# Second attention: who begins the transfers of the turned probabilities, and in which units the values are taken

### What does this kernel compute?

```python
scale = DIM_HEAD ** (-0.5)              # 64 ** -0.5
q = hidden_states @ Wq
k, v = jnp.split(hidden_states @ Wkv, 2, axis=-1)
...
scores = jnp.einsum('bid,bjd->bij', q, k) * scale
probs = jax.nn.softmax(scores, axis=2)
out = jnp.einsum('bij,bjd->bid', probs, v)
...
return _batch_to_heads(out, HEADS) @ Wo + bo
```

### What does the change do?

Half of the 16 transfers of each quad, those from the upper two bands, are begun by Pool on a semaphore of their own; the sync engine begins the other half. Whoever waits for a quad now waits for both semaphores. Pool's later weight splits move into its loop over the units. The value products of a block, which were spread over the last five units of each eight, are taken in the last four.

```diff
-    VALUES_AT = [[], [], [], [0, 1], [2], [3, 4], [5], [6, 7], [], [], [], [0], [1, 2], [3, 4], [5], [6, 7]]
+    VALUES_AT = [[], [], [], [], [0, 1], [2, 3], [4, 5], [6, 7], [], [], [], [], [0, 1], [2, 3], [4], [5, 6, 7]]
...
+        quad_in_pool = [sem(f"quad_in_pool{i}") for i in range(plan.RING)]
...
+        def as_turned(m, a, c):
+            return turned[BANDS[a], m % plan.TURNED, c].rearrange("p k t i -> p (k t i)")
+
+        def in_place(m, a, c):
+            return probsT[BANDS[c], m % plan.RING, a].rearrange("p k i -> p (k i)")
...
                 sp.wait_ge(turned_ready, QUAD * (m + 1))
                 if m >= plan.RING:
                     sp.wait_ge(values_done, (m - plan.RING) // L1_PER + 1)
-                for a, from_band in enumerate(BANDS):
-                    for c, to_band in enumerate(BANDS):
-                        sp.dma_start(probsT[to_band, m % plan.RING, a].rearrange("p k i -> p (k i)"),
-                                     turned[from_band, m % plan.TURNED, c].rearrange("p k t i -> p (k t i)")).then_inc(quad_in[m % plan.RING], 16)
+                for a in range(2):
+                    for c in range(4):
+                        sp.dma_start(in_place(m, a, c), as_turned(m, a, c)).then_inc(quad_in[m % plan.RING], 16)
...
-                        pe.wait_ge(quad_in[m % plan.RING], 256 * (m // plan.RING + 1))
+                        pe.wait_ge(quad_in[m % plan.RING], 128 * (m // plan.RING + 1))
+                        pe.wait_ge(quad_in_pool[m % plan.RING], 128 * (m // plan.RING + 1))
...
-                    dve.wait_ge(quad_in[before % plan.RING], 256 * (before // plan.RING + 1))
+                    dve.wait_ge(quad_in[before % plan.RING], 128 * (before // plan.RING + 1))
+                    dve.wait_ge(quad_in_pool[before % plan.RING], 128 * (before // plan.RING + 1))
...
+            def place_part_of_quad(m):
+                pool.wait_ge(turned_ready, QUAD * (m + 1))
+                if m >= plan.RING:
+                    pool.wait_ge(values_done, (m - plan.RING) // L1_PER + 1)
+                for a in (2, 3):
+                    for c in range(4):
+                        nc.gpsimd.dma_start(in_place(m, a, c), as_turned(m, a, c)).then_inc(quad_in_pool[m % plan.RING], 16)
...
-            for g in range(1, L1_PASSES):
-                split(g)
+            for u in range(U):
+                if (g := plan.weights_at(u, plan.SPLIT_AT)) is not None:
+                    split(g)
+                if u % QUAD == QUAD - 1:
+                    place_part_of_quad(u // QUAD)
```

### What did one profiled run look like?

How to read it: one execution, slowest core, us unless ns; L and a number is a source line. 1 busy time by engine, 2 the same in 40 slices (tenths; PEclk the granted TensorE clock), 3 DMA queues, 4 the chain that set the end, 5 groups by cost and what they waited for, 6 DMA issues and landing times. The chain is left out here.

```text
span 1632.5 us, 20102 instructions
## 1 busy us (share of the span) xinstructions
PE 1335.2 (82%) x6408; PEld 783.8 (48%) x6408; DVE 1294.7 (79%) x2123; ACT 803.7 (49%) x1324; POOL 143.2 (9%) x157
## 2 busy tenths in 40 slices
PE   5999999956778787887868778787878558999998
PEld 3444444434434444343444434344433236888886
DVE  6888878457778878787887868787887467999998
ACT  2266666625444545444454444444544225666665
POOL 3312222111000000000000000000000001111110
PEclk9999999877789989898999989898988779999999
DMA  5600110002777777768677777867786607666663
GB/s 183 206 28 27 38 43 2 2 1 58 167 180 167 169 171 179 161 145 198 154 160 180 171 161 160 195 159 167 158 189 147 154 15 164 156 153 154 153 153 78
DMA packets 82089, 216.53 MB, mean 133 GB/s; under 512 B 22080, under 2 KB 31936, under 8 KB 77824
## 3 DMA queue, kind: packets, MB, share of 16 engines
q1 hardware_dynamic: 81840, 215.18, 56.3%
q10 hardware_dynamic: 144, 0.07, 0.0%
HBM read 54.07 MB, written 9.96 MB: 39 GB/s over the span
## 5 line engine op out<-in xcount | busy, mean ns | idle before, releaser
L861 PE MATMUL a_out_ps<-a_probsT,a_v 128*64 128x512 f32 x1024 | 296.5, 695 | 176.2 <-issue 176.2
L1011 ACT ACTIVATE a_probs<-a_scores,a_neg_max 128x1024 f32<-128x1024 f32 x256 | 285.1, 1114 | 236.1 <-DVE a_neg_max L919 234.5
L919 DVE TENSOR_REDUCE a_neg_max<-a_scores 128x1 f32<-128x1024 f32 x256 | 309.6, 1209 | 92.8 <-PE a_scores L850 90.0
L928 DVE STREAM_TRANSPOSE a_turned<-a_probs 128x1024 f32<-128x1024 f32 x256 | 316.1, 1235 | 30.0 <-DMA a_probsT<-a_turned 24.4
L849 PE MATMUL a_scores<-a_k_hi,a_q 128*128 128x512 f32 x512 | 229.0, 447 | 9.1 <-ACT a_probs L1011 5.9
L861 PEld LDWEIGHTS a_out_ps<-a_probsT,a_v 128*64 128x64 f32 x1024 | 68.4, 152 | 306.2 <-issue 306.2
L850 PE MATMUL a_scores<-a_k_lo,a_q 128*128 128x512 f32 x512 | 211.4, 413 | 0.0
L579 ACT ACTIVATE a_probsT<-a_slots 128x1024 f32<-128x1024 f32 (+1 forms) x192 | 153.3, 810 | 105.5 <-PE a_slots L401 104.1
L849 PEld LDWEIGHTS a_scores<-a_k_hi,a_q 128*128 128x128 f32 x512 | 103.2, 202 | 105.6 <-issue 48.9
L1302 ACT ACTIVATE silu<-gate 128x512 f32<-128x512 f32 x132 | 79.0, 599 | 98.0 <-PE gate L1258 97.9
L1358 DVE TENSOR_TENSOR h_lo<-h,h_hi 128x512 fp32r<-128x512 f32 x132 | 113.0, 856 | 0.1
(11 more groups left out here) (191 smaller groups left out, 2116.5 us busy)
## 6 DMA issues: line engine op xcount, KB each, us to landing
a_probsT<-a_turned SPq DMA_DIRECT2D x1024, 128.0 KB, 2.4
moe_comb<-comb_dram SPq DMA_DIRECT2D x64, 512.0 KB, 6.4
a_k_hi<-a_k_hi SPq DMA_DIRECT2D x64, 128.0 KB, 2.3
a_k_lo<-a_k_lo SPq DMA_DIRECT2D x64, 128.0 KB, 2.3
moe_w<-moe_w_dram SPq DMA_DIRECT2D x33, 192.0 KB, 4.8
a_q<-stacks_dram SPq DMA_DIRECT2D x32, 128.0 KB, 2.7
a_k<-stacks_dram SPq DMA_DIRECT2D x8, 512.0 KB, 3.8
stacks_dram<-a_probsT SPq DMA_DIRECT2D x6, 512.0 KB, 5.0
```

The source lines that it names most:

```text
L861: last = nc.tensor.matmul(out_ps[rows, :], v[:, s % BATCH, k, rows], probsT[:, (L1_PER * n + h) % plan.RING, :, k, :], start=k == 0, stop= ...
L919: nc.vector.tensor_reduce(neg_max[:, i:i + 1], scores[:, u % plan.SLOTS, :], axis=AX.X, op=ALU.max, negate=True).then_inc(max_ready, 1)
L928: nc.vector.transpose(turned[:, m % plan.TURNED, :, :, t, :], probs[:, u % plan.PROBS, :].rearrange("p (k c i) -> p c k i", c=4, i=32)).th ...
L1011: nc.scalar.activation(probs[:, u % plan.PROBS, :], scores[:, u % plan.SLOTS, :], ACT.Exp, bias=neg_max[:, j:j + 1], accum_out=sums[:, n % ...
```

### What were the times without the change?

| | before |
|---|---|
| time, median of 3 runs | 1639.72 us (1634.99 to 1641.82) |
| profiled execution, its own time | 1634.32 us |
| its span | 1632.5 us |
| TensorE busy | 1335.2 us, 82% |
| VectorE busy | 1294.7 us, 79% |
| ScalarE busy | 803.7 us, 49% |
| Pool busy | 143.2 us, 9% |
| hardware DMA queue, share of 16 engines' span | 56.3% |
| mean granted TensorE clock | 0.907 |

### What happened to the run time?

Change in run time: -8.0%.

| | before | after |
|---|---|---|
| time | 1640.77 us median (1634.99 to 1644.15, 4 runs) | 1509.84 us median (1505.36 to 1512.38, 4 runs) |
| ratio of after to before | | 0.9202, 95% interval 0.9166 to 0.9239 |
| span of the profiled execution | 1632.5 us | 1510.6 us |
| first to last value product of the second attention | 428.4 to 1311.5 us, 883.1 us | 433.3 to 1188.0 us, 754.7 us |
| TensorE and VectorE busy in that stage | 695 and 686 us | 655 and 682 us |

The kernel is 8% faster, and the stretch from the first to the last value product gives 128 us of it. The page after has its busy times and its slices (one slice is 37.8 us), the costliest groups (busy us, mean ns, idle before and its releaser), and the transfers with their median time from issue to landing; the fence behind it has the same lines of the page before.

A forecast was written before the change was run, and what follows sets the result against it. A loop of transfers and value products was taken to bound the second attention: 13.6 plus 16.1 us, 29.7 a block, falling to about 24.5, expected 27; times 32 blocks about 86 us less, giving 1555 us, range 1505 to 1640.

The forecast's parts named there:

- The transfer part, put at 12 us: Second attention's loop: sync queue's eight issues 5.1 us, Pool's eight 8.8 us at 1.1 each; with 3.2 us to products, 12 us.
- The starting price, 13.6 us: Second attention before the change: transfer time in one turn of the loop, from products ending 927.74 to next starting 941.31 us.
- The product part, put at 12.4 us: Second attention's loop: value products spread over four units instead of five take 12.4 us, against 16.1 us before.
- with engines that wait for each other in turn I expect 27 us for a block: Second attention: 27 us expected per block, above the loop's 24.5 us; times 32 blocks about 86 us less.
- The loop's own sum: Second attention after the change: transfers of 12 us plus products of 12.4 us, about 24.5 us for a block.
- 29.7 us, one long block: Second attention before the change: one turn, 13.6 us of transfer plus 16.1 us of products, for eight units; 32 blocks.
- VectorE's work is a floor: Second attention: VectorE's work, 579.51 of 730 us, limits a block to 23.6 us of 29.7; TensorE's is about the same.
- The 69.9 us that VectorE waited for scores: Second attention before the change: VectorE waits 69.9 us for scores in 720 us because of the loop.
- The strongest way to the other side: Pool needs 2 us per transfer beside VectorE's work; loop 31.6 us, kernel about 1700 us; slower by over 0.5% given 0.14.
- The later first byte of Pool's transfers: Transfers begun by Pool: first byte at about 1 us against 0.6 us for the sync engine's, from the skill, unseen in rows.

### Why was the prediction right, and what it sized wrongly?

The prediction was 1555 us (1505 to 1640), the measurement 1509.84: the direction and the mechanism held, and the gain of 131 us was larger than the 86 us forecast. The measured time lies close to the lower end of the range, and some of the terms were off in opposite directions.

**The main cause.** The second attention was held by a loop: a block's second quad may be moved only when the value products of the block before are done, and the next value products wait for it. One turn of it is a transfer part, from the last value product of one block to the first of the next, and a product part, from there to the block's last value product. The loop was closed in all 31 turns of the kernel before (the value products start 0.09 us after the last landing) and of the kernel after (0.2 to 0.35 us). The change shortens both parts of that loop. With Pool beginning eight transfers and the units of before, the kernel took 1572.41 us, 66 us less; with the new units and all sixteen transfers on the sync queue it took 1575.49 us, 63 us less; both together save 131 us. The mean block of the stage went from 28.0 us to 26.0 and 25.9 with one part each and to 23.9 with both. Over the stage the transfer parts fell from 379 to 336 us and the product parts from 505 to 419. No run took the wait for the ring away by itself, as a fourth quad in the ring would; that the ring's wait is a link of the loop is read from the kernel's code and the timelines.

**The transfer part, put at 12 us by eight Pool issues at an assumed 1.1 us.** It measured 11.1 us (mean of two blocks; 10.8 over the stage), but not by that sum. Pool needs 492 ns for one, its eight are issued in 3.9 us, and the sync queue's eight then take 7.5 us in the median, up to 8.3, where eight used to take 5.1. The two issuers together outrun the 16 transfer engines, which moved 210 GB/s over one transfer part and 243 GB/s at full share right behind it (787.0 to 798.4 and 798.4 to 803.5 us), and a transfer lands in 4.6 us for 2.4. Halving the bytes separates the two limits: it took the kernel before only from 1640.9 to 1619.96 us, as sixteen issues still took 10 us, and it took the changed kernel from 1509.84 to 1447.38 us (0.9202 to 0.8816 of the kernel before). So the issue rate was the limit before and the bytes are the limit after. The starting price, 13.6 us, was that of one block; the transfer parts of the kernel before are 12.0 to 13.6 us long, 12.2 in the mean.

**The product part, put at 12.4 us for 16.1 by four units for five.** It measured 13.2 us for 16.4 (13.1 for 15.8 over the stage). The size was nearly right, though four fifths of 16.1 would be 12.9, and the prediction does not say where 12.4 comes from. What it consists of is TensorE's own work: the kernel before had TensorE busy 16.09 of 16.10 us there. Taking the products in four units moves the scores of one unit out of it, into the time in which TensorE waits, and from every second block a projection as well: of two neighbouring product parts the one held 68 matmuls and now holds 61, the other 55 and now 51. The rest is the clock. The start behind a wait runs at 1.2 GHz, in the changed kernel for a shorter time (granted clock 0.71 in the first 5 us, 0.50 in the kernel before) and in one block of two not at all. The prediction had no term for the clock; in the stage from 500 to 1100 us it is 0.96 for 0.89. It is no small term: with Pool beginning eight transfers and the units of before, the product parts fell by 18 us over the stage with the same work in them.

**The step that failed: "with engines that wait for each other in turn I expect 27 us for a block".** The loop's own sum was 24.5 us and the measured block is 23.9. The 2.5 us of allowance on top were not there; times 32 they are 80 us, more than the whole miss of 45. Another error went the other way: the sum started from 29.7 us, one long block, while the mean of the stage was 28.0. So the gain of a block was 4.1 us (28.0 less 23.9), where 29.7 less 27 gives 2.7. That the miss stayed at 45 us is in part luck: the long starting block made good 1.7 us of the 2.5. It was luck, too, that the sum of 24.5 us came so near, with its transfer term 1.2 us too long and its product term 0.7 us too short against the means of the stage, 10.8 and 13.1 us.

**"VectorE's work is a floor", 23.6 us.** As a limit it holds, and the floor is 22.1 us: with half the bytes VectorE was busy 99% and the kernel took 1447.38 us. The prediction had the share right, 579.51 of 730 us, and took it of the long block; of the mean block, 28.0 us, it gives 22.2. VectorE did not set the time before the change. Taking the maximum over half the keys, which took some 4 us out of VectorE in each block, left the kernel before at 1638.85 us. The 69.9 us that VectorE waited for scores followed from the loop, as the prediction said. The same step made the changed kernel slower, 1535.01 us: TensorE came to the transfers earlier and waited longer, and the product parts took 437 us for 419, in many blocks at a lower clock.

**The strongest way to the other side, Pool at 2 us for each transfer beside VectorE's work.** It did not occur. The turns take 1232 ns with Pool issuing beside them and 1235 ns without, and Pool's 512 issues take 489 to 651 ns. The Trainium skill, page "SBUF — State Buffer", section "SBUF: two separate sides", warns that VectorE's two-port operations lock Pool out of writing its descriptors. The trace of this kernel, whose VectorE works on maxima and 32 by 32 turns, shows no such delay.

The Trainium skill, page "Trainium Kernel Development and Optimization", section "Key Constraints", says that transfers from all queues run on the same 16 engines, and that several issuers save only the issuing time. The runs agree: what the second issuer saved is issuing time, 10.1 us of the sync queue for 7.5 in each transfer part, and behind both issuers stand the same engines, with landing at 4.6 us for 2.4. The later first byte of Pool's transfers that the Trainium skill states (about 1 us for 0.6, page "DMA: Bandwidth & Descriptors", section "Latency and other measured facts") is not to be seen in the time to landing: the medians to landing are 4.5 us for Pool's and 4.6 for the sync engine's, and 2.4 and 2.5 with half the bytes.

### What carries over to other kernels?

Where a wait on a ring's release and a wait on arriving data close a loop, write it as a sum of parts between the ends that one group of operations shows in the timeline, and take a change's worth from those parts; here the two halves of the change, measured alone, added up to 129 us of 131. Read the parts over many blocks: the one block that the forecast started from was 1.7 us longer than the mean. Whether a series of transfers is held by its issuing or by its bytes decides what helps: here sixteen issues of 0.6 us back to back on one queue called for a second issuer, and once that was there, fewer bytes were what helped. Less work on an engine that is busy but not on the loop brought nothing here, and with the shorter loop it cost 25 us, as TensorE waited longer and did more of its work at the lower clock.

### What did the runs show of the hardware?

- The sync queue's issues are 591 ns in the median for 64 KB as for 128 KB when it alone issues; Pool's are 489 to 492 ns for 128 KB and 496 ns for 64 KB (32 partitions on each side).
- Beside Pool's issues the sync queue needs 7.5 us for eight transfers of 128 KB and 5.0 us for eight of 64 KB.
- With both issuing transfers of 128 KB, the stretches of the changed kernel from 787.0 to 812.2 us moved 210 to 243 GB/s, and landing goes from 2.4 to 4.6 us; at 64 KB it is 2.5 us.
- Behind three waits of 3.6 to 5.9 us TensorE's granted clock was 0.50 to 0.71 in the stretch read right behind each, and eight value matmuls took 3.4 to 3.7 us where they take 1.94 at full clock.
- The same product part of 61 matmuls took 12.6 or 12.7 us at a granted clock of 1.00 and 14.1 to 15.4 us at 0.89 to 0.81.
- Some 4 us less work for VectorE in each block made the kernel before no faster and the changed one 25 us slower.
